# A graph network on one core: two store queues, an earlier first layer, and the last source scores gathered by GpSimd

**Trace summary.** The page is one execution under the profiler, slowest core; times in us unless marked ns, Lnnn a source line. Parts: engine busy times, 40 slices in busy tenths (PEclk is TensorE's granted clock), DMA queues, the critical chain, the costliest instruction groups (busy, mean ns, idle before and its releaser), DMA issues.

```text
span 1474.2 us, 48583 instructions
## 1 busy us (share of the span) xinstructions
PE 1232.0 (84%) x21961; PEld 880.8 (60%) x21961; DVE 944.6 (64%) x1235; ACT 630.9 (43%) x1192; POOL 202.2 (14%) x177
## 2 busy tenths in 40 slices
PE   3698888866499999999999699983888888878885
PEld 2376666655244454445445699973777766666665
DVE  7599999999000010000111689988999999989993
ACT  6466666654010000001121100005787778888786
POOL 7511111100000000000000000007333232222000
PEclk9799999998799999999999799996999999999998
DMA  6968887878799789959995277731000000000000
GB/s 215 356 179 221 224 213 203 212 169 228 214 291 386 259 294 364 297 176 371 332 338 176 74 218 220 224 116 31 14 18 15 14 15 15 14 14 11 20 12 27
DMA packets 221547, 250.24 MB, mean 170 GB/s; under 512 B 47163, under 2 KB 150073, under 8 KB 221206
## 3 DMA queue, kind: packets, MB, share of 16 engines
q1 hardware_dynamic: 216454, 236.39, 51.4%
q0 software_dynamic: 4000, 10.54, 2.3%
q10 hardware_dynamic: 880, 0.13, 0.1%
HBM read 197.88 MB, written 49.14 MB: 168 GB/s over the span
## 4 chain that ended last, share of the span: by engine, by line
PE 48%; DVE 23%; DVEq 12%; DMA 6%; issue 4%; ACT 2%; SPq 2%; POOL 2%; ACTq 0%; POOLq 0%
PE banks L781 26%; PE banks L850 6%; DVE L L1322 5%; PE banks L861 5%; DVE Hw L1332 4%; DVE Lq L1504 4%; PE banks L708 4%; PE banks L818 3%; DVEq L1327 3%; DVEq L1509 3%; DVEq L1452 3%; DMA lob<-slp 3%; DVEq L1484 2%; SPq L356 1%; DVE sel L1439 1%
## 5 line engine op out<-in xcount | busy, mean ns | idle before, releaser
L1139 ACT COPY Att<-banks 128x800 f32<-128x800 f32 x400 | 308.3, 835 | 89.0 <-PE banks L850 87.5
L850 PE MATMUL banks<-Hx,Lq 64*128 64x100 f16 x6400 | 194.5, 213 | 79.5 <-DVE Hx L1513 74.2
L850 PEld LDWEIGHTS banks<-Hx,Lq 64*128 64x128 f16 x6400 | 161.7, 98 | 120.7 <-DVE Hx L1513 84.6
L708 PE MATMUL banks<-L,Hw 128*52 128x128 bf16 x4800 | 172.7, 230 | 61.1 <-DVE Hw L1332 60.4
L708 PEld LDWEIGHTS banks<-L,Hw 128*52 128x52 bf16 x4800 | 149.6, 111 | 96.8 <-DVE Hw L1332 65.8
L1513 DVE TENSOR_TENSOR Hx<-Hq,wdup 128x3328 f16<-128x3328 f16 x100 | 193.4, 1975 | 4.1 <-issue 0.4
L861 PE MATMUL banks<-Att,xa 128*32 128x128 f32 x5000 | 182.4, 288 | 0.0
L1016 ACT COPY rows<-banks 116x512 f32<-116x512 f32 x200 | 117.8, 589 | 118.7 <-PE banks L708 113.9
L818 PE MATMUL banks<-Tp,lob 128*128 128x100 bf16 x2418 | 151.0, 209 | 9.7 <-DVE sel L1439 7.4
L818 PEld LDWEIGHTS banks<-Tp,lob 128*128 128x128 bf16 x2418 | 146.8, 99 | 13.3 <-issue 5.4
L781 PE MATMUL banks<-pieces,xs 128*128 128x512 f32 (+1 forms) x350 | 137.6, 552 | 19.6 <-DMA pieces<-adj 18.8
(11 more groups left out here) (178 smaller groups left out, 1231.2 us busy)
## 6 DMA issues: line engine op xcount, KB each, us to landing
pieces<-adj SPq DMA_DIRECT2D x90, 1280.0 KB, 9.2
adj<-rows SPq DMA_DIRECT2D x200, 208.0 KB
lob<-slp SPq DMA_DIRECT2D x26, 992.0 KB, 5.9
ea<-in_edge_attr SPq DMA_DIRECT2D x25, 512.0 KB, 5.0
ea<-in_edge_attr SPq DMA_DIRECT2D x13, 480.0 KB, 6.6
ea<-in_edge_attr SPq DMA_DIRECT2D x12, 448.0 KB, 6.5
hib<-slp SPq DMA_DIRECT2D x78, 64.0 KB, 4.5
pieces<-adj SPq DMA_DIRECT2D x15, 320.0 KB, 3.2
```

Of the source, the lines that this page charges most:

```text
L708: mm = pe.matmul(bank[m % 2][c * U:c * U + 2 * HIP, v * P:(v + 1) * P], Hw[n % 2][:, pp, k, :, :].rearrange("p d i -> p (d i)"), L[n % LB] ...
L850: m = pe.matmul(bank[i % 3 * 2 + d][:, v * H * NB:(v + 1) * H * NB].rearrange("p (h i) -> p h i", h=H), Lq[n % 2][rows, pp, :], Hx[n % 2][ ...
L1139: m = act.copy(o, banks[:, i2:i2 + 2, 0:4 * H * NB].rearrange("p d (q i) -> p d i q", q=4))
```

**Old kernel.**

- median of three runs: 1475.12 us
- the profiled execution: its time, its span: 1476.03 us, 1474.2 us
- TensorE, VectorE, ScalarE, GpSimd busy: 84%, 64%, 43%, 14%
- mean granted TensorE clock: 0.94
- adjacency stage, layers and norm, scores, attention: where they end: about 371, 841, 991, 1474 us
- chain that ended last: layer matmuls (line 781): 26%

**Reference program.**

```python
def spmm(x):                                   # _L0: x is 3125 x 128, 103125 edges sorted by dst
    msgs = edge_val[:, None] * x[edge_col]
    return jax.ops.segment_sum(msgs, edge_row, num_segments=n)
acc = cur = ebds
for _ in range(3):
    cur = spmm(cur)
    acc = acc + cur
x = _layernorm(x + acc)

h = (node_features @ W_node.T).reshape(num_nodes, 4, 32)     # _L1
e = (edge_features @ W_edge.T).reshape(num_edges, 4, 32)
att = jnp.sum(jnp.concatenate([h[src], h[tgt], e], -1) * a, axis=-1)
att = jnp.where(att > 0, att, 0.2 * att)
m = jnp.maximum(segment_max(att, tgt), 0.0)
ex = jnp.exp(att - m[tgt])
denom = segment_sum(ex, tgt) + (num_edges - deg)[:, None] * jnp.exp(-m)
h_prime = segment_sum((ex / denom[tgt])[:, :, None] * h[src], tgt)
x = _layernorm(x + h_prime)
```

**Patch.** Half of the adjacency's stores (those of the second half of the rows in `rows`) are issued by ScalarE after it has copied the half block; SP keeps the others. The order of the first pieces is new: pieces 0 to 3 of chunk 0, then 0 to 3 of chunk 1, then the last pieces of both, then the rest as before. The first eight are loaded into four places of the ring as soon as the blocks that they hold have landed; TensorE does the first four between the octets of the last four blocks, one matmul at a time, and the others behind the last octet. The two chunks use other PSUM banks. The source scores of all nodes are also written to a table in DRAM, and for the last 3 of 26 edge groups GpSimd gathers the scores from it by 93 indirect DMAs of 128 rows (16 bytes each), so TensorE's selection runs over 23 groups; VectorE adds the gathered scores at the end.

```diff
-AHEAD = 3
-FREE = NB - 4
+AHEAD = 4
+FREE = NB - 6
+LEAD = 2 * AHEAD
...
+GH = 3
+MH = NH - GH
...
+ORDER = [(0, c, q) for c in range(2) for q in range(AHEAD)] + [(0, c, AHEAD) for c in range(2)]
+ORDER += [(l, c, q) for l in range(LAYERS) for c in range(NCH) for q in range(NPC) if (l, c) not in ((0, 0), (0, 1))]
...
+        def place_of(i):
+            return i % AHEAD if i < LEAD else (i - LEAD + AHEAD) % RING
...
             def load_piece(n):
-                c, q = n // NPC % NCH, n % NPC
-                if n >= RING:
-                    sp.wait_ge(s["pc_used"], n - RING + 1)
+                l, c, q = ORDER[n]
+                if n >= AHEAD:
+                    sp.wait_ge(s["pc_used"], (n - RING if n >= LEAD else n - AHEAD) + 1)
...
+            def load_early(k):
+                for h in range(RH):
+                    sp.wait_ge(s[f"adj{h}"], half_stores(h, 2 * PC * (ORDER[k][2] + 1)))
+                load_piece(k)
...
                         sp.wait_ge(s["oct_sb"], 4 * (n + 1))
-                        for c in range(2):
-                            for d in range(2):
-                                r0 = c * U + d * HIP
-                                d0 = d * U + c * HP + hf * HP // 2
-                                sp.dma_start(adj[j, d0:d0 + HP // 2, :].rearrange("d (i n) -> i d n", n=P),
-                                             rows[n % RH][r0:r0 + HIP, :, :, :].rearrange("i o v n -> i (o v) n")).then_inc(s[f"adj{n % RH}"], 16)
+                        for d in range(2):
+                            r0, d0 = d * HIP, d * U + hf * HP // 2
+                            sp.dma_start(adj[j, d0:d0 + HP // 2, :].rearrange("d (i n) -> i d n", n=P),
+                                         rows[n % RH][r0:r0 + HIP, :, :, :].rearrange("i o v n -> i (o v) n")).then_inc(s[f"adj{n % RH}"], 16)
...
-                        for h in range(RH):
-                            sp.wait_ge(s[f"adj{h}"], half_stores(h, 2 * PC * AHEAD))
-                        for n in range(AHEAD):
-                            load_piece(n)
+                        load_early(0)
+                    if j >= FREE:
+                        load_early(j - FREE + 1)
+                for k in range(NB - FREE + 1, LEAD):
+                    load_early(k)
...
+            def store_scores(b0, b1):
+                sp.dma_start(tab[b0 * P:b1 * P, :].rearrange("(b p) h -> p b h", p=P), ssrc[:, b0:b1, :]).then_inc(s["tab_out"], 16)
+
             def scores():
+                sp.wait_ge(s["part_ready"], NCH - 1)
+                store_scores(0, NB - 1)
+                sp.wait_ge(s["part_ready"], NCH)
+                store_scores(NB - 1, NB)
...
+            def scores():
+                pool.wait_ge(s["lohi_sb"], 1)
+                pool.wait_ge(s["tab_out"], 32)
+                for k in range(GH):
+                    for u in range(SH):
+                        t = (MH + k) * SH + u
+                        pool.indirect_dma_start(out=got[:, k, u, :], out_offset=None, in_=tab,
+                                                in_offset=bass.IndirectOffsetOnAxis(ap=src_t[:, t:t + 1], axis=0))\
+                            .then_inc(s[f"got{k}"], 16)
...
+            def piece(i, ks):
+                l, c, q = ORDER[i]
+                if ks[0] == 0:
+                    pe.wait_ge(s[f"pc{place_of(i)}"], pieces_count(i))
+                w = len(blocks_of(c)) * P
+                for k in ks:
+                    b = q * PC + k
+                    m = pe.matmul(chunk_bank(l * NCH + c)[:, 0:w], (xs, xa, xb)[l][:, b, :], pieces[:, place_of(i), k, 0:w],
+                                  start=(b == 0), stop=(b == NB - 1))
+                if ks[-1] == PC - 1:
+                    m.then_inc(s["pc_used"], 1)
...
+                            if j >= NB - AHEAD and hf * 4 + o in (1, 3, 4, 5, 6):
+                                i, k = j - (NB - AHEAD), (1, 3, 4, 5, 6).index(hf * 4 + o)
+                                if i == 0 and k == 0:
+                                    pe.wait_ge(s["ld_x"], 48)
+                                    pe.wait_ge(s["eaT_sb"], NE)
+                                piece(i, (k,))
...
+                for i in range(AHEAD, len(ORDER)):
+                    l, c, q = ORDER[i]
+                    n = l * NCH + c
+                    if q == 0 and n == 2:
+                        pe.wait_ge(s["oct_sb"], 8 * NB)
...
+                    piece(i, range(PC))
+                    if n == 2 and q < 2:
+                        chunk_turned(0, q)
...
-                for h in range(NH):
+                for h in range(MH):
                     pe.wait_ge(s["lt_ready"], h + 1)
...
+                        act.wait_ge(s["oct_sb"], 4 * (n + 1))
+                        for d in range(2):
+                            r0, d0 = U + d * HIP, d * U + HP + hf * HP // 2
+                            act.dma_start(adj[j, d0:d0 + HP // 2, :].rearrange("d (i n) -> i d n", n=P),
+                                          rows[n % RH][r0:r0 + HIP, :, :, :].rearrange("i o v n -> i (o v) n")).then_inc(s[f"adj{n % RH}"], 16)
...
+                dve.tensor_copy(ssrc[:, b0:b0 + n, :], score)
...
+                for k in range(GH):
+                    h = MH + k
+                    dve.wait_ge(s[f"got{k}"], 16 * SH)
+                    dve.tensor_tensor(elog[:, h * SH:(h + 1) * SH, :], elog[:, h * SH:(h + 1) * SH, :], got[:, k, :, :], ALU.add)\
                         .then_inc(s["z_ready"], 1)
```

More of the change, by code:

```diff
@@ L101, in attr_count, with ends_chunk @@
     return 16 * sum(len(attr_loads(i)) for i in range(m % RE, m + 1, RE))
+ORDER = [(0, c, q) for c in range(2) for q in range(AHEAD)] + [(0, c, AHEAD) for c in range(2)]
+ORDER += [(l, c, q) for l in range(LAYERS) for c in range(NCH) for q in range(NPC) if (l, c) not in ((0, 0), (0, 1))]
+assert AHEAD == NPC - 1 and AHEAD <= RING
+def ends_chunk(n):
+    return max(i for i, (l, c, q) in enumerate(ORDER) if l * NCH + c == n) + 1
 def half_stores(h, n):
@@ L130, in build @@
     slp = dram("slp", (2, NT, P), BF16)
+    tab = dram("tab", (NP, H), F32)
     z_d = dram("z_d", (E + U, H), F32)
@@ L152, in build @@
         negb = sb("negb", [P, NB, U], BF16)
-        sdst = sb("sdst", [P, NB, H], F32)
+        sdst, ssrc = sb("sdst", [P, NB, H], F32), sb("ssrc", [P, NB, H], F32)
         Tp, tps = sb("Tp", [P, 3, H, NB], BF16), sb("tps", [P, 2, BPB, H], F32)
@@ L200, in build @@
             lob, hib = sb("lob", [P, 4, HE], BF16, c), sb("hib", [P, 4, TG, P], BF16, c)
-            sel = sb("sel", [P, 2, SH, H], F32, c)
+            sel, got = sb("sel", [P, 2, SH, H], F32, c), sb("got", [P, GH, SH, H], F32, c)
         with ExitStack() as c:
@@ L248, in build @@
             var_ready std_ready x1_ready x1T_ps x1T_sb h_ps h_sb part_ready
-            bc0 bc1 bc2 bc3 bh0 bh1 bh2 bh3 lt_ready p4_ps p4_sb  z_ready z_out z_pad pad_out
+            tab_out got0 got1 got2 bc0 bc1 bc2 bc3 bh0 bh1 bh2 bh3 lt_ready p4_ps p4_sb  z_ready z_out z_pad pad_out
             zr0 zr1 zr2 lhd0 lhd1 lhd2 lg_step lg_ready s1_sb e_sb f_sb fe_sb zhi_sb zlo_sb sum_sb q_ps wdup_sb hx_ready set_ps set_sb pr_ps oT_sb t_ps fin_sb y_sb outs scale_sb
@@ L275, in edge_tiles, with chunk_bank, pieces_count @@
                           last[LP * SH:LP * SH + LU].rearrange("(o u) -> o u", o=1)).then_inc(signal, 16)
+        def chunk_bank(n):
+            return bank[5 + n] if n < 2 else bank[n % 2]
+        def place_of(i):
+            return i % AHEAD if i < LEAD else (i - LEAD + AHEAD) % RING
+        def pieces_count(i):
+            return 16 * sum(place_of(k) == place_of(i) for k in range(i + 1))
         def blocks_of(c):
@@ L333, in load_piece @@
             def load_piece(n):
-                c, q = n // NPC % NCH, n % NPC
-                if n >= RING:
-                    sp.wait_ge(s["pc_used"], n - RING + 1)
+                l, c, q = ORDER[n]
+                if n >= AHEAD:
+                    sp.wait_ge(s["pc_used"], (n - RING if n >= LEAD else n - AHEAD) + 1)
                 w = len(blocks_of(c)) * P
-                sp.dma_start(pieces[:, n % RING, :, 0:w], adj[q * PC:(q + 1) * PC, :, c * BANK:c * BANK + w].rearrange("j p n -> p j n"))\
-                    .then_inc(s[f"pc{n % RING}"], 16)
+                sp.dma_start(pieces[:, place_of(n), :, 0:w], adj[q * PC:(q + 1) * PC, :, c * BANK:c * BANK + w].rearrange("j p n -> p j n"))\
+                    .then_inc(s[f"pc{place_of(n)}"], 16)
+            def load_early(k):
+                for h in range(RH):
+                    sp.wait_ge(s[f"adj{h}"], half_stores(h, 2 * PC * (ORDER[k][2] + 1)))
+                load_piece(k)
             def adjacency():
@@ L384, in layers @@
                     sp.wait_ge(s[f"dup{k}"], 16 * len(range(k, NB, 3)))
-                for n in range(AHEAD, RING):
+                for n in range(LEAD, LEAD + 5):
                     load_piece(n)
@@ L388, in layers @@
                 edge_tiles(sp, src_t[:, :], src, s["ld_st"])
```

(53 more changed lines are left out.)

**After the run.** Run time went down by 2.7%.

The changed kernel takes 1433.32 us (1431.77 to 1435.05, 4 runs) beside 1475.48 us of the kernel before on the same chip: a ratio of 0.9727, 95% interval 0.9699 to 0.9756.

The account below looks back on a forecast made before the run. The prediction took the adjacency stage's handover through DRAM and TensorE's score stage as the bounds: 1475 - 23 - 10 = 1442 us, range 1422 to 1470.

Parts of the forecast that it names:

- The boundary: End of the adjacency stage, handed over through DRAM: TensorE stands 18.8 us while SP issues 24 stores; 23 us gained.
- That takes five pieces, about 21 us, out of what follows: Adjacency end: eight pieces before the last store instead of three, at 4.4 us each, shorten the work after 402.6 us.
- Stores from two queues end a few us earlier; the piece loads and the matmuls between octets take that back: Adjacency end: splitting stores over two queues gains a few us, lost again to competing piece loads and matmuls between octets.
- the 1.38 us of a store: Adjacency end: SP's issue time per store, read from 24 stores over 33.2 us.
- Matmuls between the octets cost a few us: Adjacency stage: four pieces between octets, where TensorE has room but VectorE none, take back a few us.
- The way to a slower kernel, ScalarE's issues holding up its copies: Adjacency stage: two issues at 1.38 us lengthen ScalarE's half block to 6.7 us, about 25 us; chance of slower 0.10.
- Gathers, 10 of 17.5 us: Score stage: three groups fewer save 17.5 us, of which 10 counted, as 93 gathers need 116 to 142 us.
- its 1.25 to 1.53: Score stage: us per GpSimd gather, 0.95 plus 0.30 at best and 1.53 on average over 25.
- the 2 between 21 and 23: Adjacency end: the difference between about 21 us for five pieces and the 23 us counted as gained.

**Why the time was right and its reasons were not all.**

**The main cause.** The kernel before lost its time at the end of the adjacency stage, where TensorE stood 18.8 us until the last stores had landed and been loaded back, and that is where 30.3 of the 44.2 us between the two traces were won; 12.6 more were won in the score stage, where gathers replace 3 of 26 groups. The two means that were meant for the wait (a second store queue, work put ahead of the wait) are enough for it: put into the kernel before without anything of the gathers they took it from 1471.8 to 1442.9 us (ratio 0.9792). The stores were late because one engine issued them all and each took it long: 1.150 us in the median, from rows that begin 224 bytes behind a multiple of 256 bytes in SBUF. With 32 unused bytes ahead of these rows and no other edit the kernel took 1450.7 us instead of 1471.7 (ratio 0.9863), the median issue of a store fell to 0.761 us, and TensorE didn't stand at all. The change holds such a move too, as a third means that the diff shows only as a new tile: its copy of the source scores moves the rows to 128 bytes behind a multiple, and that copy and the table, unused, made the kernel before 15.7 us faster (1458.0 against 1473.6 us). Beside the other two means it gave nothing in the time that the runs show: with the queue, the early pieces and the unused copy and table the kernel took 1446.7 us (0.9823), without copy and table 1442.9 (0.9792), and the intervals overlap. In the traces of these two the scores begin 5.0 us earlier with copy and table and take 5.1 us longer; why they take longer is open.

- *The boundary*: rightly read. TensorE's 18.8 us of waiting and SP's late stores were the place (24 from 360.2 us on, of which 19 were still to start when the octets ended at 370.0), and the sum there, 23 us forecast, was 30.3 by the traces.
- *"That takes five pieces, about 21 us, out of what follows"*: the step that failed. The early pieces alone in the kernel before gave 5 us (1466.6 against 1471.8), since SP, behind with its stores, issued the first early load 21 us later than in the changed kernel (333.9 against 312.5 us) and TensorE stood 13.9 us for it inside the adjacency stage. In the changed kernel TensorE was three pieces ahead when it went on, not five: three pieces of 4.37 us are 13.1 us. The seventh and eighth of the early pieces needed no late store, but SP issued the load of the seventh only behind its own last stores, at 376.4 us; it was there at 386.7, 4.4 us later than the last store itself.
- *"Stores from two queues end a few us earlier; the piece loads and the matmuls between octets take that back"*: the other half of the same miss. The stores landed 14.8 us earlier (382.3 against 397.1 us), TensorE went on 16.0 us earlier, since SP came to its loads earlier, and 16.0 + 13.1 = 29.1 of the 30.3 us. With two queues alone the kernel took 1452.0 us, 20.1 below 1472.0. The prediction took the 1.38 us of a store as given and asked only who issues it. The Trainium skill, DMA: Bandwidth & Descriptors, Issuing engines are not separate DMA queues, says that issuing from several engines saves only the sequencer's time for issuing, which is usually small beside the DMA itself. Here it was not small: SP issued without a pause from 360.2 to 393.4 us, 23 us beyond the end of the octets, and a second issuer was worth 20.1 us.
- *What is worth what*: the three means overlap, so each one's worth hangs on what else is there. Alone in the kernel before, the queue gave 20.1 us, the new tile's place 15.7 and the early pieces 5.1; all three together, without the gathers, gave 25.3 (1446.7 against 1472.0). On top of the queue the pieces gave 9 more. With the place first, the ratios go 0.9887 (place alone), 0.9863 (and pieces), 0.9823 (and the second queue), 0.9727 (and the gathers); of 1475.5 us that is 16.7, 3.5, 5.9 and 14.2 us. The steps of 3.5 and 5.9 us are no larger than the intervals of these ratios (0.4%, 6 us, to each side), and which of the two meant means matters more there is open.
- *Matmuls between the octets cost a few us*: rightly read. Four pieces, 17.5 us of matmuls at 4.37 us a piece, went in and the octets ended 4.6 us later (374.6 against 370.0 us); TensorE's granted clock in the 20 us from 340 rose from 0.89 to 1.00.
- *The way to a slower kernel, ScalarE's issues holding up its copies*: it didn't come. These issues took 0.45 us in the median and not 1.38, and VectorE was busy 156.81 of 160 us in both kernels.
- *Gathers, 10 of 17.5 us*: the mechanism was right and the size low, 12.6 us by the stages, 13.4 us by the run without gathers (1446.7 against 1433.3), 9.6 by the one that has neither gathers nor their table (1442.9). The prediction cut the gain because gathers might end late. They took 1.40 us each, within its 1.25 to 1.53, and ended 8 us before the last selected group. A group took 6.06 us, where 5.9 had been read. What was lost of three groups, 18.2 us, went elsewhere: the first reduction waited 4.2 us for a store that stands behind the table's, which made the first group 1.5 us longer; the other 22 groups took 6.19 us each, 2.8 us together; the tail with three additions took 1.4 us more. A fourth gathered group made VectorE wait 35.7 us at the end and the kernel some 27 us slower than the changed one (1459.9 us, one run).

So the sum came out 9 us high with one term right in kind and the larger one put together from the wrong parts: that 23 came as near to 30.3 as it did is luck, as two pieces too many were counted there, and the 16 us by which TensorE went on earlier were taken as the 2 between 21 and 23.

**What to carry to other kernels.**

Where a queue's issues run close to what the stage needs, look first at what one issue costs: the start of the rows in SBUF within 256 bytes was worth as much here as a second queue, for 32 bytes. Any new tile moves all tiles allocated behind it, so a change that adds memory needs a control with that memory unused; without one, the run with all stores back on one queue would have put the second queue at 6 us, where alone it gave 20. Means that close the same gap don't add up; try each alone, and on its own ground. A load that is meant to run ahead must also stand ahead in its queue's program: here the seventh piece's stood behind the last stores.

**What the runs showed of the hardware that was not expected.**

A store of 208 KB in runs of 512 bytes was issued in 1.150, 1.035 and 0.761 us (medians) with its rows 224, 128 and 0 bytes behind a multiple of 256. From 280 to 340 us the DMA engines were busy 76% at 171 GB/s in the kernel before, 73% at 183 with the rows 128 bytes behind, and 57% at 154 with them at the multiple. The Trainium skill, DMA: Bandwidth & Descriptors, How a descriptor splits into AXI transactions, says that a transaction must begin at a 256-byte boundary, so that a run which begins elsewhere also costs the bytes ahead of it. As an estimate by that page such a run takes 23, 20 and 16 beats, ratios of 1, 0.87 and 0.70; the medians agree, with 1, 0.90 and 0.66; they are times of issuing and not of the transfers. The small tiles behind the rows moved with them, two of which also pass through DMA (64 KB a block stored from one, against 1664 KB from the rows); they weren't moved apart.

A gather of 128 rows of 16 bytes took GpSimd 1.25 us alone and up to 2.2 while VectorE compared an index tile (0.95 and at most 1.89 us, each with its 0.30). The Trainium skill, SBUF — State Buffer, Who interferes with whom, says that VectorE in its two-port modes, which a comparison with a scalar can enter, locks GpSimd out of the ports that it shares with it, whoever issues first having them. The trace agrees in that the two gathers beside a comparison shown above took 1.60 and 1.82 us while the comparisons took 1.24 and 1.25; the first of these gathers had started 0.25 us ahead of its comparison and was the one to take longer all the same.
